# Expert outputs scattered by token during the experts, 64-row groups in two column strips, and a sixth shared chunk ahead of the experts

## The edit

Expert outputs no longer go to slots_y and back through 64 gathers. Each row in slots_x carries two more numbers (its output row and the code of its first expert), from which VectorE works out a destination per row (dest); GpSimd scatters each finished tile to rows_y, ordered by token, while the experts run, and 8 plain loads bring all rows back. An expert's rows are padded to 64 (G), so a tile of 128 rows holds two groups of possibly different experts, and 72 tiles are needed. The gate/up and down products of the two groups are two matmuls in two column strips (tile_position 0 and 64); the roles of weights and tokens in gate/up are swapped, and so the product must be transposed again (ht, copy_h). The shared part of chunk 5 moves ahead of the experts (CB = 6), and combine takes up to 3 tiles for each hidden step instead of 2.

```diff
-CB = 5
+CB = 6
...
-ST = (2 * T * P + E * (P - 1)) // P
+G = P // 2
+ST = -(-(2 * T * P + E * (G - 1)) // P)
 ST = -(-ST // 8) * 8
+SH = 2 * ST
+XW = D + 2
+NZ = 12
...
-    slots_x = nc.dram_tensor("slots_x", (ST * P, D), F32, kind="Internal").ap()
-    slots_y = nc.dram_tensor("slots_y", (ST * P, D), F32, kind="Internal").ap()
+                  gwT, wgu, wdn, sgT, suT, sdT, ident_d, tri_d, normpair_d, desc16_d, iota_d, yrow_d, out):
+    slots_x = nc.dram_tensor("slots_x", (ST * P, XW), F32, kind="Internal").ap()
+    rows_y = nc.dram_tensor("rows_y", (4 * P + 2 * T * P, D), F32, kind="Internal").ap()
...
-        WE = XN3[:, 3072:4096].rearrange("p (b n) -> p b n", b=2)
-        YG = XN3[:, 4096:8192].rearrange("p (b d) -> p b d", b=16)
+        GE = ARENA[:, 0:SH * E].rearrange("p (s e) -> p s e", e=E)
+
+        XE = XN3[:, 0:4 * XW].rearrange("p (b d) -> p b d", b=4)
+        XET = XN3[:, 1040:1552].rearrange("p (b d) -> p b d", b=2)
+        ESIL = XN3[:, 1552:1808].rearrange("p (b d) -> p b d", b=2)
+        HEM = XN3[:, 1808:2064].rearrange("p (b d) -> p b d", b=2)
+        HE = XN3[:, 2064:2320].rearrange("p (b d) -> p b d", b=2)
+        YE = XN3[:, 2320:3344].rearrange("p (b d) -> p b d", b=4)
+        WE = XN3[:, 3344:3344 + 4 * EW].rearrange("p (b n) -> p b n", b=4)
+        YG = [a[:, 2048 * i:2048 * i + 2048].rearrange("p (t w d) -> p t w d", t=TPC, w=2) for a in (XN3, ARENA) for i in range(4)]
...
             def load(s, k):
 
                 wait(sp, e_t, s - 3)
+                wait(sp, e_dest, s - 3)
                 sp.dma_start(XE[:, k % 4, :], slots_x[bass.ds(s * P, P), :]).then_inc(xe_in[k % 4], 16)
-
-            def store(s, k):
-                sp.wait_ge(e_yev, s + 1)
-                sp.dma_start(slots_y[bass.ds(s * P, P), :], YE[:, k % 4, :]).then_inc(ye_out[k % 4], 16)
 
             for s in range(8):
                 load(s, s)
             with sp.Fori(1, ST // 8) as g:
                 for k in range(8):
                     load(8 * g + k, k)
-                    store(8 * g + k - 8, k)
-            for s in range(ST - 8, ST):
-                store(s, s)
+            for k in range(4):
+                sp.wait_ge(ye_out[k], 16 * (ST // 4))
+            per_token = rows_y[4 * P:4 * P + 2 * T * P, :].rearrange("(p t w) d -> p t w d", t=T, w=2)
+            for c in range(CH):
+                sp.dma_start(YG[c], per_token[:, TPC * c:TPC * c + TPC, :, :]).then_inc(yg_in[c], 16)
...
-            for k in range(4):
-                pool.wait_ge(ye_out[k], 16 * (ST // 4))
-            for t in range(T):
-                if t >= 8:
-                    pool.wait_ge(comb, t - 7)
-                for j in range(2):
-                    k = 2 * (t % 8) + j
-                    pool.indirect_dma_start(YG[:, k, :], None, slots_y,
-                                            bass.IndirectOffsetOnAxis(ap=SLOT[:, j, t:t + 1], axis=0)).then_inc(yg_in[k], 16)
+            for s in range(ST):
+                pool.wait_ge(e_dest, s + 1)
+                pool.wait_ge(e_yev, s + 1)
+                pool.indirect_dma_start(rows_y, bass.IndirectOffsetOnAxis(ap=DEST[:, s % 8:s % 8 + 1], axis=0),
+                                        YE[:, s % 4, :], None).then_inc(ye_out[s % 4], 16)
...
-            def gu(s, k):
+            def gu(s, k, w):
+
                 pe.wait_ge(e_w, s + 1)
                 pe.wait_ge(e_tev, s + 1)
                 wait(pe, e_h, s - 1)
-
-                for i in range(2):
-                    for h in range(KD):
-                        last = mm(pK[k % 2][:, P * i:P * i + P], WE[:, k % 2, 2 * FF * h + FF * i:2 * FF * h + FF * i + FF],
-                                  XET[:, k % 2, h * P:h * P + P], start=(h == 0), stop=(h == KD - 1))
+                for h in range(KD):
+                    for a, src in ((0, ARENA[:, 2 * FF * h:][:, bass.ds(w, 2 * FF)]), (1, WE[:, k % 4, 2 * FF * h:2 * FF * h + 2 * FF])):
+                        last = mm(pK[k % 2][G * a:G * a + G, 0:2 * FF], XET[:, k % 2, h * P + G * a:h * P + G * a + G], src,
+                                  start=(h == 0), stop=(h == KD - 1), skip_group_check=True, tile_position=(0, G * a))
                 last.then_inc(e_gu, 1)
 
+            def ht(s, k):
+                pe.wait_ge(e_h, s + 1)
+                wait(pe, e_hev, s - 1)
+                pe.transpose(pF[k % 2][:, 0:P], HEM[:, k % 2, :], IDENT[:, :]).then_inc(e_ht, 1)
+
             def dn(s, k, w):
-                pe.wait_ge(e_h, s + 1)
+                pe.wait_ge(e_hev, s + 1)
                 wait(pe, e_yev, s - 1)
-                mm(pO[k % 2][:, 0:D], HE[:, k % 2, :], ARENA[:, bass.ds(w + KD * 2 * FF, D)]).then_inc(e_dn, 1)
-
-            w = experts_of(0, 8, mybir.EngineType.PE)
+                for a, src in ((0, ARENA[:, KD * 2 * FF:][:, bass.ds(w, D)]), (1, WE[:, k % 4, KD * 2 * FF:EW])):
+                    last = mm(pO[k % 2][G * a:G * a + G, 0:D], HE[:, k % 2, G * a:G * a + G], src,
+                              skip_group_check=True, tile_position=(0, G * a))
+                last.then_inc(e_dn, 1)
...
                 tx(s, s, s // 4)
                 if s >= 1:
-                    gu(s - 1, s - 1)
-                if s == 2:
+                    gu(s - 1, s - 1, w[s - 1])
+                if s >= 2:
+                    ht(s - 2, s - 2)
+                if s == 3:
                     pe.wait_ge(s_res, TPC * CB)
-                if s >= 2:
-                    dn(s - 2, s - 2, w[s - 2])
+                if s >= 3:
+                    dn(s - 3, s - 3, w[s - 3])
...
+                step(dve.tensor_copy(XN3T[:, :, D], YROW[:, 0:T]))
+                step(dve.tensor_copy(XN3T[:, :, D + 1], PK1))
...
+                for a in range(2):
+                    rows = slice(G * a, G * a + G)
+                    step(dve.tensor_scalar(ECODE[rows, :], TMP[0][rows, 0:SH].rearrange("p (s a) -> p a s", a=2)[:, a, :],
+                                           float(E - 1), -1.0, ALU.min, ALU.mult))
+                step(dve.tensor_scalar(ECODE[:, :], ECODE[:, :], float(E), None, ALU.add))
+
+                dve.tensor_scalar(EID[:, :, :], TMP[0][:, 0:SH].rearrange("p (s a) -> p a s", a=2), float(E - 1), float(EW),
+                                  ALU.min, ALU.mult).then_inc(eid_rdy, 1)
...
-                wait(dve, e_gu, s - 1)
-                dve.tensor_copy(WE[:, k % 2, :], ARENA[:, bass.ds(w, KD * 2 * FF)]).then_inc(e_w, 1)
+                wait(dve, e_dn, s - 3)
+                dve.tensor_copy(WE[:, k % 4, :], ARENA[:, bass.ds(w, EW)]).then_inc(e_w, 1)
+
+            def dest(s, k, n):
+
+                dve.wait_ge(xe_in[k % 4], 16 * (n + 1))
+                wait(dve, ye_out[k % 4], 16 * (n - 1))
+                dve.scalar_tensor_tensor(DESTF[:, k:k + 1], XE[:, k % 4, D + 1:D + 2], ECODE[:, bass.ds(s, 1)], XE[:, k % 4, D:D + 1],
+                                         ALU.is_equal, ALU.add).then_inc(e_row, 1)
+                dve.wait_ge(e_row, s + 1)
+                dve.tensor_scalar(DEST[:, k:k + 1], DESTF[:, k:k + 1], YROW[:, T + k % 4:T + k % 4 + 1], None, ALU.max).then_inc(e_dest, 1)
 
             def hidden(s, k):
                 dve.wait_ge(e_silu, s + 1)
+                wait(dve, e_ht, s - 1)
+                dve.tensor_tensor(HEM[:, k % 2, :], ESIL[:, k % 2, :], pK[k % 2][:, FF:2 * FF], ALU.mult).then_inc(e_h, 1)
+
+            def copy_h(s, k):
+                dve.wait_ge(e_ht, s + 1)
                 wait(dve, e_dn, s - 1)
-                dve.tensor_tensor(HE[:, k % 2, :], ESIL[:, k % 2, :], pK[k % 2][:, FF:2 * FF], ALU.mult).then_inc(e_h, 1)
+                dve.tensor_copy(HE[:, k % 2, :], pF[k % 2][:, 0:P]).then_inc(e_hev, 1)
...
             def combine(t):
+                dve.wait_ge(yg_in[t // TPC], 16)
                 for j in range(2):
-                    k = 2 * (t % 8) + j
-                    dve.wait_ge(yg_in[k], 16 * (t // 8 + 1))
                     if j:
                         dve.wait_ge(comb1, t + 1)
-                    dve.scalar_tensor_tensor(X[:, t, :], YG[:, k, :], RW[:, j, t:t + 1], X[:, t, :],
+                    dve.scalar_tensor_tensor(X[:, t, :], YG[t // TPC][:, t % TPC, 1 - j, :], RW[:, j, t:t + 1], X[:, t, :],
...
-                    pair = max(0, min(T, 2 * (NF * (u - CB) + f) - 3) - tiles)
+                    pair = max(0, min(T, 3 * (NF * (u - CB) + f) - 3) - tiles)
...
+        "yrow": np.concatenate([4 * P + 2 * np.arange(T * P).reshape(P, T), np.arange(4 * P).reshape(4, P).T], 1).astype(np.float32),
```

More of the change, by code:

```diff
@@ L46 @@
 NPREP = 2
-NLATE = 4
+NLATE = 5
 def r32(a):
@@ L62, in decoder_layer @@
                   xwq, xbq, xwkT, xbk, xwvT, xbv, xwoT, xbo,
-                  gwT, wgu, wdn, sgT, suT, sdT, ident_d, tri_d, normpair_d, desc16_d, iota_d, out):
-    slots_x = nc.dram_tensor("slots_x", (ST * P, D), F32, kind="Internal").ap()
-    slots_y = nc.dram_tensor("slots_y", (ST * P, D), F32, kind="Internal").ap()
```

(121 more changed lines are left out.)

## The program it belongs to

```python
shared = jax.nn.silu(x @ shared_w_gate.T) * (x @ shared_w_up.T) @ shared_w_down.T      # hidden 704
shared = shared * jax.nn.sigmoid(x @ shared_gate_w.T)
probs = jax.nn.softmax(x @ gate_w.T)                       # 16 experts
rw, sel = jax.lax.top_k(probs, 2); rw = rw / rw.sum(axis=-1, keepdims=True)
combine = jnp.zeros((N, 16)).at[jnp.arange(N)[:, None], sel].set(rw)
g, h = jnp.split(jnp.einsum('nd,edf->nef', x, w_gate_up), 2, axis=-1)   # 256 -> 2 x 128
expert_out = jnp.einsum('nef,efd,ne->nd', jax.nn.silu(g) * h, w_down, combine)
out = expert_out + shared                                  # then added to the residual
```

## The kernel as it stood

| | |
|---|---|
| median of 3 runs | 753.63 us (753.44 to 754.54) |
| the profiled execution's own time, and its span | 755.36 us, 753.6 us |
| busy over the span: TensorE, VectorE, ScalarE, GpSimd | 90%, 52%, 39%, 31% |
| TensorE busy, 470 to 490 and 490 to 510 us | 20.00 and 20.00 of 20 us |
| TensorE busy, 510 to 530 us (granted clock 0.57) | 6.78 of 20 us |
| TensorE busy, 570 to 590 us (among the expert tiles) | 19.32 of 20 us; VectorE 7.88, ScalarE 11.66, GpSimd 0 |
| last down multiplication of an expert tile starts | 656.75 us |
| down multiplications of the shared part of chunk 5 start | 665.48, 669.66, 673.84, 676.66 us |
| TensorE busy, 690 to 710, 710 to 730, 730 to 753.6 us | 17.25 of 20, 17.41 of 20, 9.23 of 23.6 us |
| last scatter into slots_x issued, and landed | 517.69 us; 518.95 + 2.39 us |
| GpSimd's scatter and gather | 64 of each, 1007 and 1044 ns, spaced 1.27 us where nothing holds them |

### Profiler output for the unedited kernel

One profiled execution on the slowest core, in us unless ns is written; L12 is line 12 of the kernel. 1 busy time (PEld: TensorE's weight loads), 2 busy tenths in 40 slices (PEclk: granted clock), 3 DMA queues, 4 the chain that ended last, 5 costly groups with the idle time before them and its releaser, 6 DMA issues.

```text
span 753.6 us, 16247 instructions
## 1 busy us (share of the span) xinstructions
PE 675.1 (90%) x5918; PEld 530.0 (70%) x5919; DVE 392.1 (52%) x920; ACT 295.1 (39%) x625; POOL 231.4 (31%) x245
## 2 busy tenths in 40 slices
PE   4899999987799999988799999992999999999793
PEld 2688888843466766666565557882888888888572
DVE  3564556343577686663128673451334333366664
ACT  2154443463555556412213212230555555532120
POOL 3013214000023444421330067774000000077774
PEclk9999999996999999998999999996999999999997
DMA  8941111100001111001110058223455555434453
GB/s 255 348 186 60 57 56 56 57 3 1 1 1 57 57 57 56 30 28 57 57 56 1 0 198 319 98 98 111 134 161 161 160 159 161 138 105 129 152 159 125
DMA packets 49949, 77.34 MB, mean 103 GB/s; under 512 B 8368, under 2 KB 38896, under 8 KB 48624
## 3 DMA queue, kind: packets, MB, share of 16 engines
q1 hardware_dynamic: 42784, 59.61, 22.7%
q0 software_dynamic: 6144, 16.79, 7.2%
q10 hardware_dynamic: 976, 0.33, 0.2%
HBM read 34.76 MB, written 33.55 MB: 91 GB/s over the span
## 4 chain that ended last, share of the span: by engine, by line
PE 63%; POOL 16%; DVE 7%; issue 6%; DMA 5%; ACT 2%; SPq 0%; DVEq 0%; POOLq 0%; ACTq 0%
PE pO L752 18%; PE pK L752 15%; PE pF L752 13%; PE pT L752 10%; POOL slots_x L509 8%; POOL XN L519 5%; DMA XN<-slots_y,SLOT 3%; PE pT L1195 3%; PE pT L940 2%; POOL ARENA L482 2%; PE pT L772 1%; ACT ARENA L588 1%; DMA ARENA<-in_xwvT 1%; DVE ln_st L1246 1%; DVE X L1674 1%
## 5 line engine op out<-in xcount | busy, mean ns | idle before, releaser
L519 POOL DMA_INDIRECT XN<-slots_y,SLOT x64 | 66.8, 1044 | 159.7 <-DMA slots_y<-XN 140.5
L752 PE MATMUL pO<-SPLIT 128*128 128x256 f32 (+2 forms) x456 | 75.1, 313 | 13.7 <-DVE SPLIT L1495 12.0
L752 PE MATMUL pK<-XN 128*128 128x128 f32 x640 | 86.9, 280 | 0.0
L509 POOL DMA_INDIRECT slots_x<-XN,SLOT x64 | 64.5, 1007 | 66.4 <-DVE SLOT L1589 47.2
L431 POOL TENSOR_SCALAR ln_ve<-ln_mv 128x4 f32<-128x4 f32 x24 | 5.6, 231 | 257.0 <-DVE ln_mv L1250 255.9
L752 PEld LDWEIGHTS pO<-SPLIT 128*128 128x128 f32 (+1 forms) x456 | 65.0, 193 | 21.5 <-DVE SPLIT L1495 13.6
L752 PEld LDWEIGHTS pK<-XN 128*128 128x128 f32 x640 | 79.5, 195 | 0.5
L752 PE MATMUL pT<-SPLIT 128*128 128x256 f32 (+1 forms) x480 | 75.5, 310 | 0.0
L752 PEld LDWEIGHTS pT<-SPLIT 128*128 128x128 f32 x480 | 66.0, 193 | 11.0 <-issue 6.1
L1651 DVE TENSOR_TENSOR XN<-XN,pK 128x128 f32<-128x128 f32 x80 | 23.1, 288 | 73.2 <-ACT XN L723 68.0
L656 ACT ACTIVATE WQO<-pK 128x512 f32<-128x512 f32 (+1 forms) x48 | 28.3, 594 | 62.9 <-PE pK L752 62.8
(11 more groups left out here) (215 smaller groups left out, 1353.8 us busy)
## 6 DMA issues: line engine op xcount, KB each, us to landing
slots_x<-ARENA SPq DMA_DIRECT2D x10, 1024.0 KB, 4.6
XN<-slots_x SPq DMA_DIRECT2D x80, 128.0 KB, 2.1
slots_y<-XN SPq DMA_DIRECT2D x80, 128.0 KB, 1.9
X<-in_x SPq DMA_DIRECT2D x8, 512.0 KB, 5.6
XN<-ARENA SPq DMA_DIRECT2D x8, 512.0 KB, 2.9
XT<-ARENA SPq DMA_DIRECT2D x8, 512.0 KB, 3.1
ARENA<-in_wgu SPq DMA_DIRECT2D x2, 2048.0 KB, 14.2
out<-X SPq DMA_DIRECT2D x8, 512.0 KB, 3.5
```

Of the source, the lines that this page charges most:

```text
L509: pool.indirect_dma_start(slots_x, bass.IndirectOffsetOnAxis(ap=SLOT[:, j, t:t + 1], axis=0), XN3T[:, t, :], None).then_inc(sc, 16)
L519: pool.indirect_dma_start(YG[:, k, :], None, slots_y, bass.IndirectOffsetOnAxis(ap=SLOT[:, j, t:t + 1], axis=0)).then_inc(yg_in[k], 16)
L752: return pe.matmul(out_, lhsT, rhs, start=start, stop=stop, **kw)
```

## A guess before measuring

TensorE was taken to bound the expert tiles, TensorE and VectorE at equal pace the tail: expert start 534 us, plus 130 for 72 tiles and filling, plus 58 for the tail, is 722; predicted 723 us, 706 to 742.

## Timing with the edit

The kernel now needs 2.2% more time.

The changed kernel takes 770.18 us (769.6 to 771.52) beside 753.54 us for the kernel before (four runs of each): a ratio of 1.0221, 95% interval 1.0196 to 1.0246. It is slower by 16.6 us; 723 us was forecast. The profiled execution after has a span of 768.0 us.

| | before | after | forecast |
|---|---|---|---|
| first input transpose of an expert tile | 523.4 us | 536.0 us | 534 us |
| from there to the first matmul of the shared part behind the experts | 133.7 us (80 tiles) | 172.7 us (72 tiles) | 130 us |
| from there to the end | 96.5 us | 59.3 us | 58 us |

What follows compares the result with a forecast made beforehand.

Steps and rivals of the forecast that it cites:

- filling: Expert part: 4 us added to 72 tiles at 1.75 us, 130 us together, ending at 664 us.
- The price of the tile: Expert tiles: 1.65 us of TensorE work, taken as 1.75 us a tile, where 1.54 us stood before.
- the sum: TensorE's work on an expert tile: gate/up near 0.89, down near 0.44, new transpose about 0.11, 1.65 us in all.
- the attention part: Source of the strip price: sixteen strip records, eight products of 512 columns, took 1.92 us in four strips, so side by side.
- the register reads of the sequencer: Expert tiles: VectorE's chain with register loads and self-waits, named as one way a tile could reach 2.3 us.
- The sixth chunk: Before the experts: fills TensorE's 13.11 us idle time, costs about 23.7 us, moves expert start from 523.4 to 534 us.
- The tail: Behind the experts: two chunks on TensorE 47.4 us, 3 to begin, 8 to finish: 58 us in place of 97.
- sets its pace together with TensorE: Behind the experts: VectorE's 4.27 us a step is about TensorE's 4.18, so the two keep pace.
- VectorE's five operations: Expert tiles: a 0.62 us copy, two products or copies of 0.29, two small ones; about 1.7 us with waits.
- The forecast's way to the slower side: Expert tiles: VectorE's chain or strip weight loads take a tile to 2.3 us, kernel near 762 us; slower 0.05.

## Afterwards

### Why the prediction was wrong

**The main cause.** The kernel got slower because an expert tile takes TensorE 2.22 us where 1.54 stood before; eight tiles fewer (72 for 80) don't make up for that. The forecast took 1.75 for a tile, and 130 us for 72 tiles and filling; 172.7 us were measured. The price of the tile is the step that failed: of these 43 us, nearly all of the 47 between 723 and 770, the tile is 34 (72 times 0.47), and the other 9 come mainly from the second loss below. With the strips undone, back to groups of 128 rows in 80 tiles without the transpose of hidden rows, and with everything else of the change kept, the kernel took 730.74 us, 3.0% less than before the change (ratio 0.9696, 0.9678 to 0.9714), with 134.9 us of experts.

**What was missing in the sum.** The forecast added up columns: 0.89 for gate/up, 0.44 for down, 0.22 and 0.11 for transposes, 1.65 us. It took from the attention part that strips run side by side, which holds here too (both strips of a pair start within 0.01 us). But the attention part runs eight products, 16 strip records, in a row, and the new tile goes from full width to strips and back twice. At each change the starts stand 0.10 to 0.15 us further apart than the columns ask, and the first weight load behind it starts with its matmul instead of 0.1 to 0.2 us ahead: 0.10 + 0.15 + 0.10 + 0.15, and 0.06 for each of the two first strip pairs, is 0.62 us of 2.22. With every matmul of the tile in strips, transposes too, a tile took 1.95 us, more columns in less time, and the kernel 758.1 us; with every matmul at full width (the second group then computed with the first group's expert) a tile took 1.62 us (the kernel 751.16 us, since the idle time at the heads of the groups of 8 tiles grew to 19.7 us, and behind most of these gaps the clock fell for some us). So neither the strips themselves, nor their number, nor the chain through VectorE and ScalarE sets 2.22. This is shown. With the hidden transpose moved next to the input transposes, so that two changes a tile are left, the tile fell only to 2.06 us. Of this, 0.11 is a wait for VectorE's product, which that order puts right ahead of the transpose; the two changes cost 0.34, near half of the 0.62.

The Trainium skill, "TensorEngine Tiling (Array Packing)", section "Key Properties", says that changing the tiling mode drains TensorE. The trace is in line with that, and gives the size, which is not stated there: 0.10 to 0.15 us a change in this tile, and 0.06 on the first strip pair behind it.

**A second, smaller loss.** The forecast knew of the register reads of the sequencer, but only on VectorE. On TensorE they stand at the head of each group of 8 tiles: 1.18 to 1.44 us idle, 10.7 us in all, where the kernel before had 0.41 to 0.46 and 3.9 us. With the strips kept and the ten reads of expert offsets spread over the 8 tiles, one a tile, these gaps vanished, and the kernel took 759.86 us (ratio 1.0062, 1.0045 to 1.0079). Why ten reads leave 1.3 us idle here, and twelve 0.4 before, stays open.

**What was right.** The sixth chunk filled the idle time before the experts and put their start to 536.0 us (534 forecast). The tail, with two chunks and plain loads instead of three chunks and 64 gathers, takes 59.3 us (58 forecast) in place of 96.5; VectorE, busy 9.65 to 9.79 of each 10 us from 720 to 760, sets its pace together with TensorE (9.95 to 10.00 up to 750), as forecast. The scatter by token among the experts costs nothing that the chain of waits shows. VectorE's five operations were put at 1.7 us a tile with their waits, and are busy 1.57.

**The rival.** The forecast's way to the slower side was "VectorE's chain or the weight loads of the strips", at 2.3 us a tile and 762 us, with a chance of 0.05. Its second half came near what happened. It deserved far more: the attention rows by which the forecast priced the strips have no change of width between their 16 records, while the new tile has four changes, and so they did not bear on this price.

### What to carry to other kernels

Price strips on TensorE by the changes between strips and full width, not by columns alone; a run of strips that stands alone says nothing of work that alternates. If strips are needed, put the transposes around them into strips as well, or gather the full-width work, and look whether what was moved now stands right behind the operation that it waits for. Here none of this came near the 730.74 us of the kernel without strips. In a loop over small tiles, look at what the sequencer does at the head of the loop: ten reads of offsets in one block left 10.7 us idle here, which the profile shows only as "issue".

### What the runs showed of the hardware

- A full-width transpose behind strips, or strips behind it, starts 0.10 to 0.15 us late in this tile (0.18 in the one with two changes), and its weights are not loaded ahead; inside strips they were, by 0.10 to 0.22 us, though the loads of both strips take all 128 rows. The Trainium skill, "TensorE: Matmul & The Clock Gate", section "The mechanism", says that weight loads overlap with running matmuls only when the row group differs, though it also names loads into a background weight buffer; as it stands the first of these does not hold here, and the measurement decides.
- In the changed kernel, TensorE's idle gaps of 1.18 to 1.44 us among the experts left the granted clock at 1.00. With two changes of width a tile the gaps were 2.01 to 2.39 us; behind six of the eight the clock fell from 2.4 to 1.2 GHz for some us (strips 0.42 us apart instead of 0.21), and the 20-us stretches with them read 0.91. That order lost to the longer gaps (18.0 us for 10.7) and to the clock what it had gained: 776.87 us, and 756.97 with the offsets read one by one.
